# Strassen's scheme for the first MLP product of batches 1 to 3 in a cross-attention kernel

**Trace summary.** The page is one execution under the profiler, slowest core; times in us unless marked ns, Lnnn a source line. Parts: engine busy times, 40 slices in busy tenths (PEclk is TensorE's granted clock), DMA queues, the critical chain, the costliest instruction groups (busy, mean ns, idle before and its releaser), DMA issues.

```text
span 922.5 us, 12112 instructions
## 1 busy us (share of the span) xinstructions
PE 910.4 (99%) x4185; PEld 478.9 (52%) x4185; DVE 603.9 (65%) x1001; ACT 384.8 (42%) x1012; POOL 379.5 (41%) x394
## 2 busy tenths in 40 slices
PE   8999999999999999999999999999999999999998
PEld 6888534444445788833444444444444444444443
DVE  5988888887766898878888886666543243332112
ACT  2473475565553166357565555534211111111111
POOL 0581115455441590111756764256635335441111
PEclk9999999999999999999999999999999999999999
DMA  9935423356877615401345476710011011001001
GB/s 330 343 121 180 106 66 92 71 90 117 193 182 184 216 57 175 134 12 35 69 81 102 92 183 171 228 23 12 11 58 18 18 46 23 12 11 47 1 1 46
DMA packets 147522, 91.35 MB, mean 99 GB/s; under 512 B 120450, under 2 KB 121090, under 8 KB 146436
## 3 DMA queue, kind: packets, MB, share of 16 engines
q1 hardware_dynamic: 146884, 89.94, 37.5%
q10 hardware_dynamic: 576, 0.62, 0.2%
HBM read 56.99 MB, written 4.19 MB: 66 GB/s over the span
## 4 chain that ended last, share of the span: by engine, by line
PE 83%; issue 6%; POOL 4%; ACT 2%; DVE 2%; DMA 2%; SPq 0%; DVEq 0%; POOLq 0%
PE kvp L1243 17%; PE pair L1258 17%; PE pair L1206 14%; PE acc L1228 14%; PE kvp L1140 12%; PE pair L1162 6%; POOL x L470 2%; PE acc L1152 1%; ACT ls L625 1%; PE kvp L1183 1%; DMA hT<-xs 1%; POOL ls L480 1%; POOL xs L448 1%; DMA pt_hi<-ph 0%; DMA ls<-ctxT_dram 0%
## 5 line engine op out<-in xcount | busy, mean ns | idle before, releaser
L1073 DVE SCALAR_TENSOR_TENSOR qk_bias<-qk_bias,up 128x512 f16<-128x512 f32 x64 | 72.9, 1139 | 191.9 <-POOL qk_bias L546 191.9
L1258 PE MATMUL pair<-mreg,qk_bias 128*128 128x512 f16 x768 | 176.1, 379 | 0.2 <-DVE qk_bias L1073 0.2
L1206 PE MATMUL pair<-mreg,hT 128*128 128x512 f16 x768 | 171.6, 379 | 2.7 <-DMA hT<-xs 2.7
L690 ACT ACTIVATE qk_bias<-kvp,vec,dn_f 128x512 f32<-128x512 f32 x64 | 49.7, 777 | 209.2 <-PE kvp L1243 208.8
L1243 PE MATMUL kvp<-mreg,vreg 128*128 128x512 f16 x576 | 132.2, 379 | 0.0
L625 ACT ACTIVATE ls<-ls,ntop 128x64 f32<-128x64 f32 x512 | 125.2, 333 | 0.0
L1206 PEld LDWEIGHTS pair<-mreg,hT 128*128 128x128 f16 x768 | 74.6, 98 | 96.6 <-issue 4.4
L1258 PEld LDWEIGHTS pair<-mreg,qk_bias 128*128 128x128 f16 x768 | 74.9, 98 | 91.3 <-DVE qk_bias L1073 1.4
L1228 PE MATMUL acc<-vreg,pt_hi 128*128 128x512 f16 x512 | 115.8, 379 | 0.5 <-DMA pt_hi<-ph 0.5
L546 POOL TENSOR_SCALAR qk_bias<-qk_bias,up 128x512 f16<-128x512 f32 x64 | 45.6, 712 | 165.0 <-ACT qk_bias L690 164.7
L480 POOL TENSOR_TENSOR ls<-ls,tot 128x1024 f32<-128x1024 f32 x32 | 61.2, 1912 | 74.6 <-DVE tot L896 74.6
(11 more groups left out here) (130 smaller groups left out, 1215.6 us busy)
## 6 DMA issues: line engine op xcount, KB each, us to landing
vreg<-weights_dram SPq DMA_DIRECT2D x48, 512.0 KB, 6.1
ls<-w_dram SPq DMA_DIRECT2D x32, 256.0 KB, 2.9
mreg<-weights_dram SPq DMA_DIRECT2D x15, 512.0 KB, 5.7
x<-x_dram SPq DMA_DIRECT2D x4, 1024.0 KB, 5.7
vreg<-w_dram SPq DMA_DIRECT2D x4, 1024.0 KB, 5.4
mreg<-w_dram SPq DMA_DIRECT2D x4, 1024.0 KB, 7.2
y_dram<-x SPq DMA_DIRECT2D x16, 256.0 KB, 2.1
qk_bias<-rows_dram SPq DMA_DIRECT2D x2, 256.0 KB, 5.8
```

Of the source, the lines that this page charges most:

```text
L1073: v.scalar_tensor_tensor(gh[:, slot, 1], g32[:, slot], up[:, UP_G:UP_G + 1], gh[:, slot, 0], ALU.mult, ALU.subtract).then_inc(s_g, 1)
L1206: last = t_.matmul(pairs[slot][:, grp * BLK:(grp + 1) * BLK], hT[:, slot, half * C + c, :], m16[:, grp * GH:(grp + 1) * GH, b, c, mhalf, : ...
L1258: last = t_.matmul(pairs[q // 2][:, (q % 2) * BLK:(q % 2 + 1) * BLK], gh[:, f % 2, half, q * P:(q + 1) * P], w[:, whalf], start=(f == 0 an ...
```

**Timings so far.**

| | before |
|---|---|
| time, median of 3 | 926.34 us (924.61 to 927.24) |
| profiled execution, its own time | 924.25 us |
| span of the profile | 922.5 us |
| PE busy | 910.4 us (99%), 4185 matmuls |
| VectorE / ScalarE / GpSimd busy | 603.9 / 384.8 / 379.5 us (65 / 42 / 41%) |
| chain that ended last | PE 83%, issue 6%, POOL 4% |
| of it `fc1` (L1243) and `fc2` (L1258) | 17% and 17% |
| granted TensorE clock, in tenths | 9 or more in every slice |

**Task.**

```python
for i in (1, 2):
    h = layer_norm(x, ln_scale[i], ln_offset[i])
    x = x + cross_attention(h, ctx_2048, wq[i], bq[i], wk[i], bk[i], wv[i], bv[i], wo[i], bo[i], bias_k[i], bias_v[i])
h = layer_norm(x, ln_mlp_scale, ln_mlp_offset)
h = gelu(h @ w_fc1 + b_fc1) @ w_fc2 + b_fc2      # the change acts here
return x + h
```

**Modification.** For batches 1 to 3, `fc1` of blocks i and 8 + i is one `fc1_pair`. Its depth is split in halves (A: weights, the two output blocks by the two halves of the depth) and its 512 rows in halves (B), and seven products of half blocks replace the eight: each 6 matmuls of 256 columns (2 chunks x 3 combinations of halves). The terms of B (t1 to t4) are made on VectorE from the normalized rows, and their fp16 halves on ScalarE and GpSimd. The sums of A (s1 to s4) are made once, in batch 0 for pairs 0 and 1 and in batch 1 for pairs 2 to 7: raw weights are loaded again, four sums of 128x256 on GpSimd, the high half on ScalarE (`sums_hi`), the low half on VectorE (`sums_lo`). VectorE combines the products with seven adds for each pair. `fc2` of the previous blocks is issued between the products. Powers of two of some scales change by 4. Batch 0 keeps the plain scheme.

The core of the diff (left out: buffers, semaphores, the order of the stores):

```diff
+NF = FC // 2
+HB = 2 * P
+NE = 14
+PRODUCTS, SUMS = 7, 7
+(E_B11, E_B21, E_B22, E_T1, E_T2, E_T3, E_T4) = range(0, NE, 2)
...
+            def load_raw(i):
+                if i:
+                    sp.wait_ge(s_wsum, i)
+                else:
+                    sp.wait_ge(s_plo, ATT)
+                for half in range(2):
+                    at = (i + NF * half) * BLK
+                    sp.dma_start(w_raw[:, half], w12_d[:, at:at + BLK]).then_inc(s_raw, 16)
...
+            def terms_lo(p, first):
+                pool.wait_ge(s_ehi, p + 1)
+                if first:
+                    g.tensor_tensor(xe[:, 1, 0:BLK], xt[:, 0:BLK], xe[:, 0, 0:BLK], ALU.subtract)
+                    g.tensor_tensor(xe[:, 1, BLK:2 * BLK], xt[:, BLK + HB:2 * BLK + HB], xe[:, 0, BLK:2 * BLK], ALU.subtract)
+                else:
+                    g.tensor_tensor(xe[:, 1, 2 * BLK:NE * P], xt[:, 2 * BLK + HB:4 * BLK], xe[:, 0, 2 * BLK:NE * P],
+                                    ALU.subtract).then_inc(s_elo, 1)
+
+            def weight_sums(i, first):
+                a11, a12 = w_raw[:, 0, 0:HB], w_raw[:, 0, HB:2 * HB]
+                a21, a22 = w_raw[:, 1, 0:HB], w_raw[:, 1, HB:2 * HB]
+                if first:
+                    pool.wait_ge(s_raw, 32 * (i + 1))
+                    if i:
+                        pool.wait_ge(s_slo, i)
+                    g.tensor_tensor(w_sum[:, 0], a21, a22, ALU.add).then_inc(s_wchain, 1)
+                    g.tensor_tensor(w_sum[:, 2], a11, a21, ALU.subtract)
+                else:
+                    pool.wait_ge(s_wchain, 2 * i + 1)
+                    g.tensor_tensor(w_sum[:, 1], w_sum[:, 0], a11, ALU.subtract).then_inc(s_wchain, 1)
+                    pool.wait_ge(s_wchain, 2 * i + 2)
+                    g.tensor_tensor(w_sum[:, 3], a12, w_sum[:, 1], ALU.subtract).then_inc(s_wsum, 1)
...
+            for n in range(B * FC):
+                b, f = divmod(n, FC)
+                k = TPB * (b + 1)
+                pool.wait_ge(s_gelu, n + 1)
+                if n >= 2:
+                    pool.wait_ge(s_fc2, n - 1)
+                g.tensor_scalar(gh[:, n % 2, 0], g32[:, n % 2], up[:, UP_G:UP_G + 1], 1.0,
+                                ALU.mult, ALU.mult).then_inc(s_ghi, 1)
+                if b + 1 < B:
+                    if f in (1, 2):
+                        rstd_mlp(k + f - 1)
+                    if f in (7, 8):
+                        rstd_mlp(k + f - 5)
+                    if f in (3, 4):
+                        affine_mlp(k + f - 3)
+                    if f in (9, 10):
+                        affine_mlp(k + f - 7)
+                    if f in (6, 12):
+                        terms_lo(2 * b + f // 12, True)
+                    if f in (7, 13):
+                        terms_lo(2 * b + f // 13, False)
+                if n in (5, 11):
+                    weight_sums(0, n == 5)
+                if n in (14, 15):
+                    weight_sums(1, n == 14)
+                if b == 1 and f % 2 and f // 2 + 2 < NF:
+                    weight_sums(f // 2 + 2, True)
+                    weight_sums(f // 2 + 2, False)
+                if f >= 12:
+                    add_crow_mlp(TPB * b + f - 12)
...
+            def terms_hi(p):
+                act.wait_ge(s_terms, p + 1)
+                if p:
+                    act.wait_ge(s_hm[(p - 1) // 2 + 1], 32 * ((p - 1) % 2 + 1))
+                a.activation(xe[:, 0, 0:BLK], xt[:, 0:BLK], ACT.Copy)
+                a.activation(xe[:, 0, BLK:NE * P], xt[:, BLK + HB:4 * BLK], ACT.Copy).then_inc(s_ehi, 1)
+
+            def sums_hi(i):
+                act.wait_ge(s_wsum, i + 1)
+                if i == 6:
+                    act.wait_ge(s_fc1, FC)
+                a.activation(sum_halves(i)[:, 0], w_sum, ACT.Copy, scale=up[:, UP_W1:UP_W1 + 1]).then_inc(s_shi, 1)
...
+            for b in range(1, B):
+                for i in range(NF):
+                    k = NF * (b - 1) + i
+                    n = FC * b + 2 * i
+                    if b == 1 and i + 1 < NF:
+                        sums_hi(i + 1)
+                    act.wait_ge(s_prod, PRODUCTS * k + 1)
+                    if k:
+                        act.wait_ge(s_comb, SUMS * (k - 1) + 3)
+                    a.activation(p1, kvp[0][:, 0:HB], ACT.Copy).then_inc(s_p1, 1)
+                    act.wait_ge(s_comb, SUMS * k + 4)
+                    gelu(g32[:, 0], g32[:, 0], i).then_inc(s_gelu, 1)
+                    if b + 1 < B and i in (3, 6):
+                        terms_hi(2 * b + i // 6)
+                    act.wait_ge(s_comb, SUMS * k + 7)
+                    gelu(g32[:, 1], g32[:, 1], NF + i).then_inc(s_gelu, 1)
...
+            def rows_step(b, f):
+                k = TPB * (b + 1)
+                for r, at in enumerate((1, 2, 7, 8)):
+                    if f == at + 1:
+                        norm_mlp(k + r)
+                for r, at in enumerate((1, 2, 7, 8)):
+                    if f == at:
+                        stats_mlp(k + r)
+                if f in (5, 11):
+                    terms(2 * b + f // 11)
+
+            def terms(p):
+                b11, b21 = xt[:, 0:HB], xt[:, HB:2 * HB]
+                b12, b22 = xt[:, 2 * HB:3 * HB], xt[:, 3 * HB:4 * HB]
+                t1, t2, t3, t4 = (xt[:, (4 + r) * HB:(5 + r) * HB] for r in range(4))
+                dve.wait_ge(s_mxa, TPB + 2 * p + 2)
+                link(v.tensor_tensor(t1, b12, b11, ALU.subtract))
+                v.tensor_tensor(t3, b22, b12, ALU.subtract)
+                link(v.tensor_tensor(t2, b22, t1, ALU.subtract))
+                v.tensor_tensor(t4, b21, t2, ALU.subtract).then_inc(s_terms, 1)
+
+            def sums_lo(i):
+                dve.wait_ge(s_shi, i + 1)
+                v.scalar_tensor_tensor(sum_halves(i)[:, 1], w_sum, up[:, UP_W1:UP_W1 + 1], sum_halves(i)[:, 0],
+                                       ALU.mult, ALU.subtract).then_inc(s_slo, 1)
+
+            def add(out, a_, b_, count):
+                v.scalar_tensor_tensor(out, a_, 1.0, b_, ALU.mult, ALU.add).then_inc(s_comb, 1)
+                dve.wait_ge(s_comb, count)
...
+            for f in range(FC):
+                if f != 1:
+                    g_lo(f)
+                if f == 0:
+                    tile_out(ATT - 1)
+                    w_lo(MLP_AHEAD + 1)
+                    w_lo(MLP_AHEAD + 2)
+                    g_lo(1)
+                for k in late_blocks(f):
+                    w_lo(k)
+                rows_step(0, f)
+                if f == 12:
+                    sums_lo(0)
+            dve.wait_ge(s_xlo, ATT)
+            for b in range(1, B):
+                for i in range(NF):
+                    n = FC * b + 2 * i
+                    k = NF * (b - 1) + i
+                    if i or b > 1:
+                        g_lo(n - 1)
+                    if b == 1 and i + 1 < NF:
+                        sums_lo(i + 1)
+                    dve.wait_ge(s_prod, PRODUCTS * k + 2)
+                    dve.wait_ge(s_p1, k + 1)
+                    add(u2, kvp[1][:, 0:HB], p1, SUMS * k + 1)
+                    dve.wait_ge(s_prod, PRODUCTS * k + 3)
+                    add(t5, acc[0][:, 0:HB], u2, SUMS * k + 2)
+                    if b + 1 < B:
+                        rows_step(b, 2 * i)
+                    dve.wait_ge(s_prod, PRODUCTS * k + 4)
+                    dve.wait_ge(s_g, n - 1)
+                    add(g32[:, 0, 0:HB], kvp[0][:, 0:HB], p1, SUMS * k + 3)
+                    dve.wait_ge(s_prod, PRODUCTS * k + 5)
+                    add(g32[:, 0, HB:2 * HB], kvp[1][:, 0:HB], t5, SUMS * k + 4)
+                    dve.wait_ge(s_prod, PRODUCTS * k + 6)
+                    dve.wait_ge(s_g, n)
+                    add(g32[:, 1, HB:2 * HB], acc[1][:, 0:HB], t5, SUMS * k + 5)
+                    add(u2, acc[1][:, 0:HB], u2, SUMS * k + 6)
+                    g_lo(n)
+                    if i == 0:
+                        tile_y(b - 1, 0)
+                    dve.wait_ge(s_prod, PRODUCTS * k + 7)
+                    add(g32[:, 1, 0:HB], acc[1][:, 0:HB], u2, SUMS * k + 7)
+                    if i == 0:
+                        for q in range(1, TPB):
+                            tile_y(b - 1, q)
+                    if b + 1 < B:
+                        rows_step(b, 2 * i + 1)
+            g_lo(B * FC - 1)
+            for q in range(TPB):
+                tile_y(B - 1, q)
...
+            def product(b, bank, weights, term):
+                rows = mlp_rows_at(b)
+                for c in range(2):
+                    for whalf, half in ((0, 0), (0, 1), (1, 0)):
+                        last = t_.matmul(bank[:, 0:HB], weights[:, whalf, c * P:(c + 1) * P],
+                                         rows[:, :, half * NE + term + c, :],
+                                         start=(c == 0 and whalf + half == 0), stop=(c == 1 and whalf == 1))
+                last.then_inc(s_prod, 1)
+
+            def fc1_pair(b, i):
+                k = NF * (b - 1) + i
```

(217 more changed lines are left out.)

26 lines of the change are left out of this document (10 added, 16 removed).

**Outcome.** The edit cost 3.3% of the run time.

| | before | after |
|---|---|---|
| time, median | 926.79 us | 956.65 us (955.83 to 957.14) |
| ratio, 95% interval | | 1.0326 (1.0307 to 1.0345) |
| span of the profile | 922.5 us | 954.5 us |
| PE busy | 910.4 us | 910.1 us |
| PE not busy (span - busy) | 12.1 us | 44.4 us |

A forecast was written before the change was run, and what follows sets the result against it. TensorE was taken to bound the MLP, with a serial chain through the weight sums outlasting its loop in batch 1: 926.3 - 15.4 + 22 + 11 + 2 = 946, stated as 945 us, range 929 to 962.

The forecast's parts named there:

- this loop: Batch 1 of the MLP: weight sums on GpSimd, ScalarE and VectorE form one serial chain between first combining adds, 13.3 us against 9.6.
- Saving on TensorE: First product of each block pair: 42 matmuls of 256 columns replace 24 of 512, saving 0.64 us a pair, 15.4 us.
- Loss of 3.7 us in each of six pairs: Batch 1, pairs 1 to 6: the serial chain outlasts TensorE's 9.6 us loop, losing 22 us in all.
- 11 us more for LayerNorm steps: Batch 1: pairs also wait behind affine_mlp (two), terms_lo, rstd, and VectorE LayerNorm steps (two), 11 us more.
- The chain of engine times: Batch 1, one pair: GELU, high half, four sums, sums_hi, sums_lo, first add, B22 and the rest, 13.3 us with handovers.
- the low half of the sums on VectorE: Batch 1, sums_lo as a step of the serial chain: twice 1.14 us, 2.3 us.
- The path of the chain: Batch 1: from sums_hi through sums_lo and the first combining add to B22's product, then other products and adds, some 4.8 us.
- GpSimd's four sums: Batch 1, on the chain: four sums of 256 columns, each half of about 1.3 us, 2.7 us a pair.
- Batches 0 and 2: Loss in the batches other than batch 1, about 2 us.
- The rival: TensorE's queued second product fills the chain's gaps, stalls stay under 5 us, time 915 us; faster by over 0.3%: 0.12.

The follow-up runs named there:

- run 109: Not a run: the words are a verb and a time, matmuls of 256 columns in fp16 that run 109 ns apart.

**Why the prediction was right, and where it was too low.**

The forecast was slower, 945 us in a range of 929 to 962; the median is 956.65 us against 926.79, a ratio of 1.0326. TensorE was busy for 910.4 us before, 910.1 us after, and 897.3 us with the same matmuls and no waits for weight sums. So the span is 32.0 us longer = 32.3 us more standstill of TensorE + 12.8 us of matmuls at half clock (1.2 GHz in place of 2.4) - 13.1 us of matmul time saved.

**Main cause.** In batch 1 the weight sums lie on a serial loop through the queues of four engines. The high half of pair i + 1's sums stands ahead of the copy of P1 (the pair's first product) of pair i on ScalarE, the low half ahead of the first combining add on VectorE, and the GpSimd sums behind the previous pair's second high half. With the sums of pairs 2 to 7 left out the kernel took 916.27 us (ratio 0.9899), 4.1% under the change; with the same sums, and only the two halves moved later in their queues, 926.97 us (ratio 1.0022). Order alone is 28 of the some 40 us that the sums cost. The prediction named this loop from the diff and rows of the kernel before. It holds.

**Saving on TensorE, forecast 15.4 us.** Right in kind, a little large. It took the 256-column matmul as half of 214 ns. In batch 3 the copies of P1 are 9.77 us apart where two blocks took 10.36 us before (starts of their GELUs, 5.18 us apart); with 215.8 ns for 512 columns (5.18 / 24) the 42 short ones are 109 ns each. That is 0.59 us a pair and not 0.64. The busy time with the sums left out is 13.1 us under that of before. The Trainium skill, "TensorE: Matmul & The Clock Gate", section "Back-to-back issue gap", gives a gap of N / 2.4 + 2.5 ns for an isolated matmul at full clock: by it 215.8 and 109.2 ns, and the trace agrees. For a stream of weight loads and matmuls of 512 columns the same section has about 131 ns; the trace, which is such a stream, has 215.8 ns, and the measurement decides.

**Loss of 3.7 us in each of six pairs, and 11 us more for LayerNorm steps: 33 us. This is the term that was mis-sized.** Over the six, the pairs took 40 us more than with the sums left out, 7 us above the forecast. The chain of engine times was summed at 13.3 us a pair with TensorE's own part at full clock. Measured are 15.0 and 15.4 us in the two pairs without a LayerNorm step on GpSimd right in front of the sums, 16.3 to 17.6 us in the three with an affine step or a low half of terms there, and 15.6 us in the first, which starts at full clock and has an rstd step there. What the sum lacked is the clock: behind each wait of 3.2 to 6.3 us the granted clock is low (0.85 on average over 700 to 780 us), at 1.2 GHz, and the product and the row tile that come next, which are on the loop, take about twice as long (6 short matmuls in 1.28 us, not 0.66). Filling the waits with unused matmuls brought the clock to 0.98 and the time to 949.48 us: 6.9 us back with more work. The prediction's sum had no term for the clock, which was 1.00 throughout the MLP before; it carried that over into a stage where it expected TensorE to stand still for over 3 us at a time. The same page of the Trainium skill, section "What's actually happening", says that the array's default is the throttled state and that activity releases it; the rows here show both levels, low behind each of the six waits, and high behind four of them once they were filled (it fell again behind the two others).

One size was wrong the other way: the low half of the sums on VectorE stood in the sum at 2.3 us and took 1.28, about 1 us less in each pair. With it sized right the forecast would have been some 6 us lower, further from the result. To that extent its nearness is luck.

**The path of the chain**, forecast through the low half on VectorE and the first add to the B22 product. Right at full clock, and not quite what the kernel did. The waits in the profile end with the copy of P1 (28.4 us). Behind it TensorE has one product and half a row tile to do before the B22 product; at half clock these end 1.2 us (once 0.8 us) after VectorE's add, so it is TensorE that comes last. With the waits filled and the clock up, the B22 product starts 0.05 us behind the add in three of the pairs, just as TensorE's own work ends: the two routes are equally long. With the copy alone moved ahead of the high half the time stayed (956.99 us), and the waits, 28.7 us, ended with VectorE's adds. The B22 product came 6.5 us earlier in sum, and the matmuls from there to the pair's last product, now the slow ones, took 8.2 us longer.

**GpSimd's four sums, 2.7 us a pair.** With them left out the time fell by 22 us, or 3.7 us a pair. The adds take 0.68 us each where VectorE is quiet and 0.85 to 1.06 us beside its work on the terms and the low half of the GELU. A part of the 22 us is clock again: it rose from 0.85 to 0.97, and TensorE's busy time fell by 7.3 us.

**Batches 0 and 2, 2 us.** Small, and undersized. With the sums of pairs 2 to 7 left out TensorE stands still 16.9 us in all against 12.1 us before, 4.8 us more over the whole kernel. The rival, that the gaps would be filled and the time be 915 us, didn't come about; with the sums of pairs 2 to 7 left out the kernel took 916.27 us.

**Open.** With the sums moved later 12 us are still lost in batch 1. VectorE ends the waits, and the longest of them (2.4 us) goes back to GpSimd's queue; which share is the sums' volume and which their new place was not tried. Of the 12.8 us of half clock 3.9 were left with the waits filled, so what a clock that never falls would give was not measured.

**What to carry to other kernels.**

A scheme that takes work from the busiest engine pays by the engines beside it. Before it is built in, walk the loop of one iteration through every queue, in program order, and sum it with what stands ahead of each step: here a 9.8 us loop was given a 15 us circuit while no engine but TensorE was over 52% busy (700 to 780 us). Work for the next iteration belongs behind the steps of this one in each queue. And where a wait of several microseconds is forecast on TensorE, count the matmuls behind it at half clock if they are on that loop; moving other matmuls into that place, as with the copy of P1, gains nothing while they are on the loop too.

**What the runs showed of the hardware.**

- Matmuls of 256 columns in fp16, each with its own weight load, run 109 ns apart; the load (98 ns) stays hidden. Splitting 512 columns in two costs 2.6 ns (2 x 109.2 - 215.8).
- After six waits of 3.2 to 6.3 us the granted clock fell to its lower level each time; TensorE's busy time rose by 12.8 us, some 2 us for each. With the waits filled by unused matmuls, the clock fell behind what was left of two of them (2.8 and 2.0 us) and not of two others (1.7 and 2.1 us).
- GpSimd and VectorE slow each other: GpSimd's add of 128x256 takes 0.68 us alone and 0.85 us and more while VectorE's instruction has two SBUF inputs, and VectorE's low half of the GELU takes 0.75 us alone and 1.67 us where an `affine_mlp` runs on GpSimd. The Trainium skill, "GPSIMD Engine Reference", section "1. Specifications", names the SBUF interfaces as shared with VectorE and contention with its instructions of two SBUF inputs; the traces agree.
